# A graph layer on eight cores: a finer interleaving of three engines' orders, and the adjacency asked for one group of x earlier

## The diff under test

The adjacency's transfers wait for group 1 of x, not group 2. The helper generators of ScalarE and VectorE give way after each instruction, and the three programs list the steps one by one. `columns` is cut into `columns`, `inverses`, `weights_of` and `shift`, with semaphores of their own. On TensorE the weights' product stands ahead of the first transposes, the column sums are spread among the products of the groups, the idle products (17 before, 18 after) stand elsewhere, all in bank 6, and low parts are taken group by group.

```diff
-ADJ_AFTER = 2
+ADJ_AFTER = 1
...
@@ scalar
-            high(0)
-            squares(0)
-            for g in range(1, SPLIT):
-                high(g)
-                squares(g)
-                if g == SPLIT - 1:
-                    lengths(0)
-                keep_zT(g - 1)
+            high(0)
+            some(square_steps, 4)
+            high(1)
+            some(square_steps, 3)
+            keep_zT(0)
+            high(2)
+            keep_zT(1)
+            some(square_steps, 5)
+            high(3)
+            some(square_steps, 4)
+            lengths(0)
+            keep_zT(2)
...
+            keep_zT(5)
+            some(scale_steps, 1)
+            some(square_steps, 1)
+            some(scale_steps, 1)
             high(7)
-            corrections(0)
+            some(square_steps, 1)
+            some(scale_steps, 1)
             keep_zT(6)
+            some(scale_steps, 1)
+            some(square_steps, 1)
+            some(scale_steps, 1)
             lengths(1)
...
             mean_column(0)
-            corrections(6)
-            corrections(7)
-            mean_row(0)
+            some(scale_steps, 5)
             squared_probes(0)
             squared_probes(1)
+            some(scale_steps, 3)
+            mean_row(0)
+            some(scale_steps, 8)
...
@@ vector
             def prepare_vector():
                 dve.wait_ge(v_made, 1)
                 dve.tensor_copy(wg_s[:, 0:1], pV)
-                step(dve.tensor_copy(probe[:, 0:1], pV))
-                step(dve.tensor_tensor(rest[0][:, :], pV, probe[:, 0:1], ALU.subtract))
+                step.start(dve.tensor_copy(probe[:, 0:1], pV))
+                yield
+                step.end()
+                step.start(dve.tensor_tensor(rest[0][:, :], pV, probe[:, 0:1], ALU.subtract))
+                yield
+                step.end()
...
-            low(g - 1)
-            run(centre(g))
-            prepare_vector()
-            run(statistics(4), first)
+            low(2)
+            some(vector, 1)
+            some(stat_steps, 1)
+            some(centre_steps, 1)
+            some(vector, 1)
+            some(first, 1)
+            some(centre_steps, 1)
...
@@ tensor
             def sum_of_all(n):
+                pe.wait_ge(c_split, part(n) + 1)
+                pe.wait_ge(iq_ready, part(n) + 1)
...
-            def low_part(n, corrected):
-                pe.wait_ge(lo2_ready, corrected)
+            def low_part(n):
+                pe.wait_ge(lo2_ready, n + 1)
...
-            transposes(0)
             pe.wait_ge(w_in, 16)
             pe.matmul(pWa, waT_s, a2[:, 1:2], start=True, stop=True).then_inc(wa2_made, 1)
+            transposes(0)
+            idle_products(2)
             transposes(1)
             pe.wait_ge(wa2_ready, 1)
             pe.matmul(pV, wgT_s, wa2[:, :], start=True, stop=True).then_inc(v_made, 1)
             pe.matmul(pW2, wgT_s, wa_s, start=True, stop=True).then_inc(w2_made, 1)
+            pe.wait_ge(probe_ready, 1)
+            idle_products(1)
             transposes(2)
-            pe.wait_ge(probe_ready, 1)
             probes(0)
             probes(1)
             idle_products(2)
             transposes(3)
+            idle_products(2)
             probes(2)
-            idle_products(4)
             probes(3)
             transposes(4)
-            idle_products(1)
             maximum()
-            probes(4)
-            idle_products(1)
+            idle_products(4)
             transposes(5)
             pe.wait_ge(wsq_ready, 1)
             pe.matmul(pWsq, ones[:, :], wsq[:, :], start=True, stop=True).then_inc(wsq_made, 1)
             idle_products(3)
             high_part(0)
+            probes(4)
+            sum_of_all(0)
             probes(5)
-            idle_products(3, 7)
+            sum_of_all(1)
+            idle_products(1)
             transposes(6)
             transposes(7)
-            idle_products(3, 7)
             probes(6)
+            sum_of_all(2)
+            low_part(0)
+            idle_products(1)
             high_part(1)
+            idle_products(2)
             probes(7)
-            low_part(0, 1)
-            pe.wait_ge(c_split, 1)
-            for n in range(SPLIT):
-                sum_of_all(n)
+            sum_of_all(3)
             high_part(2)
             high_part(3)
-            low_part(1, 2)
-            pe.wait_ge(c_split, 2)
-            pe.wait_ge(iq_ready, 2)
-            for n in range(SPLIT, GROUPS):
-                last = sum_of_all(n)
-            last.then_inc(mean_made, 1)
+            sum_of_all(4)
+            sum_of_all(5)
+            sum_of_all(6)
+            low_part(1)
+            sum_of_all(7).then_inc(mean_made, 1)
             high_part(4)
+            low_part(2)
+            mean_products(0)
             high_part(5)
-            low_part(2, 3)
-            low_part(3, 4)
-            mean_products(0)
+            low_part(3)
+            low_part(4)
+            low_part(5)
             high_part(6)
-            low_part(4, 5)
+            high_part(7)
+            low_part(6)
...
-            low_part(5, 6)
-            high_part(7)
-            low_part(6, 7)
-            last_low()
+            low_part(7).then_inc(summed, 1)
             outputs(0)
```

More of the change, by code:

```diff
@@ L330, in weights_of, with scale @@
                 act.activation(pp[:, batch(b)], dd[:, batch(b)], ACT.Exp, bias=negD[:, :]).then_inc(p_ready, 1)
-            def scale(g, first, end):
+            def scale(g):
                 act.wait_ge(delta_ready, part(g) + 1)
                 act.wait_ge(iq_ready, part(g) + 1)
-                for t in range(g * GT + first, g * GT + end):
+                for t in range(g * GT, (g + 1) * GT):
                     last = act.activation(zlo2[:, t, :], zhi[:, t, :], ACT.Copy, scale=delta[:, t:t + 1])
[L337 to L341, removed]
+                    if t < (g + 1) * GT - 1:
+                        yield
+                last.then_inc(scaled, 1)
+                yield
             def squared_probes(b):
@@ L358, in mean_row, with each, some @@
                 act.activation(mW[0][:, :], pMW, ACT.Copy).then_inc(mW_kept, 1)
-            high(0)
-            squares(0)
-            for g in range(1, SPLIT):
-                high(g)
-                squares(g)
-                if g == SPLIT - 1:
-                    lengths(0)
-                keep_zT(g - 1)
+            def each(of, groups=range(GROUPS)):
+                for g in groups:
+                    yield from of(g)
+            def some(of, steps):
+                for _ in range(steps):
+                    next(of, None)
+            square_steps = each(squares, [g for g in range(GROUPS) if g not in DVE_SQUARES])
+            scale_steps = each(scale)
+            high(0)
+            some(square_steps, 4)
[9 more added lines that the diff above has]
+            keep_zT(2)
             roots(0)
@@ L370, in _ @@
             logarithms(0)
+            some(square_steps, 2)
             keep_zT(3)
-            squares(4)
+            some(square_steps, 2)
             high(5)
             keep_zT(4)
+            some(square_steps, 1)
             weights_of(0)
+            some(square_steps, 1)
             weights_squares()
-            squares(5)
+            some(square_steps, 2)
             high(6)
+            some(square_steps, 1)
             keep_zT(5)
-            squares(6)
+            some(scale_steps, 1)
+            some(square_steps, 1)
+            some(scale_steps, 1)
             high(7)
-            corrections(0)
+            some(square_steps, 1)
+            some(scale_steps, 1)
             keep_zT(6)
+            some(scale_steps, 1)
+            some(square_steps, 1)
+            some(scale_steps, 1)
             lengths(1)
@@ L545, in prepare_vector @@
                 dve.tensor_copy(wg_s[:, 0:1], pV)
-                step(dve.tensor_copy(probe[:, 0:1], pV))
-                step(dve.tensor_tensor(rest[0][:, :], pV, probe[:, 0:1], ALU.subtract))
-                step(dve.tensor_copy(probe[:, 1:2], rest[0][:, :]))
-                step(dve.tensor_tensor(rest[1][:, :], rest[0][:, :], probe[:, 1:2], ALU.subtract))
+                step.start(dve.tensor_copy(probe[:, 0:1], pV))
+                yield
+                step.end()
+                step.start(dve.tensor_tensor(rest[0][:, :], pV, probe[:, 0:1], ALU.subtract))
+                yield
+                step.end()
+                step.start(dve.tensor_copy(probe[:, 1:2], rest[0][:, :]))
+                yield
+                step.end()
+                step.start(dve.tensor_tensor(rest[1][:, :], rest[0][:, :], probe[:, 1:2], ALU.subtract))
+                yield
+                step.end()
                 dve.tensor_copy(probe[:, 2:3], rest[1][:, :]).then_inc(probe_ready, 1)
+                yield
                 dve.wait_ge(w2_made, 1)
@@ L554, in prepare_vector @@
                 dve.tensor_scalar(W2[:, 0:1], idf[:, 0:1], 1.0 / IC_SCALE, None, ALU.mult)
```

(171 more changed lines are left out.)

29 lines of the change are left out of this document (11 added, 18 removed).

## The program it belongs to

```python
def reference(x, adj, W_gcn, W_att, a_att):          # x [4096,128] f32, adj [4096,4096] i32
    h = jnp.maximum(_layernorm(x, axis=-1), 0.0)
    logx = logmap0(h, 1.0)                            # column 0 is 0; the rest h[:,1:] times a factor of the row
    Wx = logx[:, 1:] @ W_gcn
    h_in = logmap0(proj(expmap0(concat([0, Wx]), 1.0), 1.0), 1.0)
    h = h_in @ W_att
    e = h @ a_att[:F] + (h @ a_att[F:]).T             # the row's own term cancels in the softmax
    att = jax.nn.softmax(jnp.where(adj > 0, e, MASK_FILL), axis=1)
    emb = proj(jax.nn.elu(att @ h), 1.0)
    return x + expmap0(jax.nn.sigmoid(logmap0(emb, 1.0)), 1.0)
```

## Baseline

| | before |
|---|---|
| time, median of 3 runs | 62.23 us (62.09 to 62.31) |
| profiled execution, span of the slowest core | 59.9 us (cores 59.1 to 59.9) |
| the profiled execution's PE busy | 36.2 us, 60% |
| DVE busy | 43.9 us, 73% |
| ACT busy | 42.7 us, 71% |
| 3 to 13 us: DVE / ACT / PE busy | 8.93 / 7.47 / 4.53 us of 10 |
| 13 to 22 us | 8.96 / 8.63 / 7.47 us of 9 |
| 22 to 33.4 us | 11.11 / 10.58 / 10.75 us of 11.4 |
| 33.4 to 44.4 us | 8.21 / 6.51 / 10.88 us of 11 |
| 44.4 to 59.9 us | 6.72 / 8.24 / 2.54 us of 15.5 |

### One profiled run, no edit

One profiled execution on the slowest core, in us unless ns is written; L12 is line 12 of the kernel. 1 busy time (PEld: TensorE's weight loads), 2 busy tenths in 40 slices (PEclk: granted clock), 3 DMA queues, 4 the chain that ended last, 5 costly groups with the idle time before them and its releaser, 6 DMA issues.

```text
span 59.9 us, 1129 instructions; the slowest of 8 cores (59.1 to 59.9 us)
## 1 busy us (share of the span) xinstructions
PE 36.2 (60%) x307; PEld 20.5 (34%) x307; DVE 43.9 (73%) x208; ACT 42.7 (71%) x166; POOL 13.9 (23%) x37
## 2 busy tenths in 40 slices
PE   0000556958996699998999799999969500000000
PEld 0000554942614383473473364344427400000000
DVE  0069998999999999999999999997015992119400
ACT  2605799999999999999959899970044679993000
POOL 4300299800004000000041773068000000063000
PEclk9999999999999955899999999999999965555555
DMA  0699989999999999999999992000000000000330
GB/s 0 184 199 197 296 291 310 191 167 172 161 167 169 161 167 164 172 172 164 164 183 180 150 169 55 0 0 0 5 0 0 0 0 0 0 11 0 93 102 2
DMA packets 2889, 6.92 MB, mean 116 GB/s; under 512 B 320, under 2 KB 832, under 8 KB 2880
## 3 DMA queue, kind: packets, MB, share of 16 engines
q0 software_dynamic: 1152, 4.19, 43.8%
q1 hardware_dynamic: 1584, 2.49, 15.1%
q10 hardware_dynamic: 144, 0.13, 0.7%
HBM read 10.75 MB, written 0.26 MB: 184 GB/s over the span
## 4 chain that ended last, share of the span: by engine, by line
DVE 50%; PE 20%; ACT 14%; DMA 5%; issue 3%; DVEq 0%
PE bank L923 16%; DVE sb_z L514 9%; DVE sb_arena L533 7%; DVE sb_pairs L508 6%; DVE sb_arena L658 6%; DMA sb_xs<-x 5%; DVE sb_e L775 2%; ACT sb_decay L435 2%; ACT sb_arena L309 2%; ACT sb_decay L450 2%; ACT sb_arena L297 2%; ACT sb_zT L303 2%; DVE sb_res L815 1%; PE bank L929 1%; DVE sb_zlo L663 1%
## 5 line engine op out<-in xcount | busy, mean ns | idle before, releaser
L909 PE MATMUL bank<-sb_id,sb_arena 128*128 128x128 f16 x64 | 6.8, 275 | 7.7 <-DVE sb_arena L533 7.6
L336 ACT ACTIVATE sb_zlo<-sb_arena,sb_delta 128x128 f16<-128x128 f16 x32 | 9.8, 386 | 0.2 <-DVE sb_delta L652 0.2
L658 DVE TENSOR_SCALAR sb_arena<-sb_raw,sb_whi 128x512 f16<-128x512 bf16 x32 | 9.7, 337 | 0.0
L508 DVE BATCH_NORM_STATS2 sb_pairs<-sb_xs 128x6 f32<-128x256 f32 x16 | 6.4, 421 | 3.6 <-DMA sb_xs<-x 3.6
L923 PE MATMUL bank<-sb_arena 128*128 128x512 f16 x32 | 8.4, 394 | 0.2 <-DVE sb_arena L658 0.2
L909 PEld LDWEIGHTS bank<-sb_id,sb_arena 128*128 128x128 f16 x64 | 5.3, 124 | 9.2 <-issue 6.6
L309 ACT ACTIVATE sb_arena<-sb_z 128x127 f32<-128x127 f32 x28 | 8.2, 295 | 0.0
L303 ACT ACTIVATE sb_zT<-bank 128x1024 f16<-128x1024 f16 x8 | 8.0, 1005 | 0.0
L923 PE MATMUL bank<-sb_arena,sb_zlo 128*128 128x512 f16 x32 | 7.7, 379 | 0.3 <-DVE sb_zlo L663 0.3
L514 DVE TENSOR_SCALAR sb_z<-sb_xs,sb_pairs 128x128 f32<-128x128 f32 x32 | 7.8, 281 | 0.0
L297 ACT ACTIVATE sb_arena<-sb_z 128x512 f16<-128x512 f32 x8 | 5.0, 622 | 3.1 <-DVE sb_z L514 3.1
(11 more groups left out here) (136 smaller groups left out, 66.2 us busy)
## 6 DMA issues: line engine op xcount, KB each, us to landing
sb_raw<-adj POOLq DMA_DIRECT2D x8, 512.0 KB, 17.5
sb_xs<-x SPq DMA_DIRECT2D x7, 256.0 KB, 6.2
sb_w_all<-weights SPq DMA_DIRECT2D x1, 257.0 KB, 5.3
out<-sb_res SPq DMA_DIRECT2D x2, 128.0 KB, 2.8
sb_xs<-x ACTq DMA_DIRECT2D x1, 128.0 KB, 3.0
sb_xs<-x SPq DMA_DIRECT2D x1, 128.0 KB, 2.8
```

Source lines behind the costliest of these rows:

```text
L336: last = act.activation(zlo2[:, t, :], zhi[:, t, :], ACT.Copy, scale=delta[:, t:t + 1])
L508: dve.bn_stats(pairs[:, k, :], pair(xs, k, 0)).then_inc(stats_ready, 1)
L658: dve.tensor_scalar(mask[:, t, :], raw[:, t, :], 0.0, whi[:, t:t + 1], ALU.is_gt, ALU.mult).then_inc(masks_ready, 1)
L909: last = pe.transpose(pZT[g % 2][:, n * P:(n + 1) * P], split[:, g * GT + k, half, :], id16[:, :])
```

## Forecast, written ahead of the run

The prediction took TensorE's products from 33.4 to 44.3 us to set the end, beginning when VectorE delivers the second weights. Sum: 62.2 - 0.6 - 0.8 + 0.3 = 61.1 us, range 60.1 to 62.4 us.

## Measured

Slower: a run takes 2.9% more time than it did.

| | before | after |
|---|---|---|
| time, median | 62.22 us (62.09 to 62.31) | 63.98 us (63.79 to 64.40) |
| ratio | | 1.029, 95% interval 1.0246 to 1.0335 |
| profiled execution, span of the slowest core | 59.9 us | 61.6 us |
| spans of the eight cores | 59.1 to 59.9 us | 59.9 to 61.6 us |

The change makes the kernel 2.9% slower; I had forecast 61.1 us.

A forecast was written before the change was run, and what follows sets the result against it.

The forecast's parts named there:

- TensorE is only in the way from the second weights on, 33.4 to 44.3 us: TensorE's products run almost without a gap there and set the end; VectorE, busy from 3.6 us, sets when they begin.
- the way to the other side: Earlier adjacency slows x and the weights by about a microsecond, early stalls, colder TensorE clock: 62.9 us; chance of slower 0.17.
- First transposes 1.4 us later, hidden by ScalarE, 0.3 us: First transposes, now behind the weights' product, start about 1.4 us later; ScalarE hides most, loss charged 0.3 us.
- VectorE asks for v earlier, within the same 0.3 us: Early in the kernel, v is made later while VectorE asks for it earlier; covered by the 0.3 us loss.
- Filling the gaps between dependent operations, 0.8 us: On VectorE, about ten dependent pairs cost 0.21 us against 0.08 us; filling most holes gains 0.8 to 1.2, taken 0.8 us.
- Column sums moved ahead of the second weights into gaps of TensorE, 0.6 us: Column sums of groups 4 to 6 move ahead of that wait: three quarters of 0.78 us, gain 0.6 us.
- The adjacency asked for earlier is worth nothing, and could at worst slow the weights: Asked for some 2 us before 7.09 us, it no longer holds up the last masks; worth nothing by itself.

## Looking back

### Why the prediction was wrong

The forecast was 61.1 us (60.1 to 62.4 us), faster; the kernel took 63.98 us against 62.22 us.

**The main cause is TensorE's new list: put alone into the kernel before, it takes the time from 62.27 us to 63.73 and 64.29 us.** The new lists of VectorE and ScalarE, put alone into it, take it to 63.12 us. TensorE's list puts work that nobody is waiting for, or that is not ready yet, ahead of work that the others wait for, in two places. The first transposes stand behind the product with the weights and start at 9.1 us instead of 6.6 us; with this one line put back the changed kernel is 1.2% slower than the kernel before instead of 2.9% (63.13 us instead of 63.98 us). And between 20 and 33 us idle products, sums and masked products stand ahead of the transposes and probes of groups 6 and 7. On cores where a product of 512 columns takes 0.43 us there, instead of 0.22 us, these come up to 1.9 us late, and ScalarE and VectorE wait. The time is that of the slowest core, and in each profiled execution of this list in the changed kernel some of the eight cores were slow there. In the kernel before such a core lost nothing: with a granted clock of 0.51 between 22 and 24 us its sums ended at 44.20 us, against 44.30 us on one with 1.00.

The slow products themselves come with the new list too. In the changed kernel all eight cores are at the low clock between 22 and 24 us, in the kernel before two of eight, and with TensorE's old list in the changed kernel none. Three of the eight stay at it from 20 to 26 us, and these are the late ones, with spans of 61.0 to 61.6 us; the five that are back at full speed by 24.6 us have spans of 59.9 to 60.3 us, not far above the 59.1 to 59.9 us of the kernel before, where no core is at the low clock between 24.6 us and the end of the sums. So over 1 us of the loss goes with the longer stretch at the low clock. Ahead of it TensorE is busy for 5.37 to 6.58 us of the 9 us from 13 to 22 us, depending on the core, and for 6.78 to 7.92 us in the kernel before; on the slowest core five idle products start there instead of eight. That their new places let the clock fall is likely from this, but no run moved them alone, and how much of so long a stretch the old list would have absorbed isn't tested either.

**The second cause is that VectorE's new list uses the weights before they have landed.** It has them at about 7.9 us, in the old list at 10.0 us. With TensorE's old list in the changed kernel, 63.30 us, the second weights follow the copy of the weights' product by 24.2 us on each of the eight cores, and that copy comes anywhere from 8.1 to 9.7 us. Each removed alone leaves most of the loss: 63.30 us with TensorE's old list, and 63.32 us with the weights used one group later and the first transposes put back, but the rest of TensorE's new list kept. With TensorE's whole old list and the weights used one group later the changed kernel took 62.76 us. The two don't add up, since each is a chain and the later one counts.

Point by point:

- *TensorE is only in the way from the second weights on, 33.4 to 44.3 us.* This is the step that failed. The prediction let VectorE alone, busy without rest from 3.6 us on, set when the second weights come, and the changes of TensorE's list ahead of them had no price but the 0.3 us for the first transposes. The runs showed that this list, changed alone, costs 1.5 to 2.0 us, and on its slowest core VectorE waited 1.50 us for TensorE's probes at 31 to 33 us. A colder clock stood only in the way to the other side, tied to the earlier adjacency, while the page before already showed a granted clock of 0.5 in two of its 40 slices between 21 and 24 us.
- *First transposes 1.4 us later, hidden by ScalarE, 0.3 us.* Mis-sized. They came 2.5 us later on the slowest core, as the product ahead of them itself began at 8.70 us instead of 7.49 us, when the weights had landed; ScalarE waited 1.68 us for them. Putting them back was worth 0.85 us by the medians, and 1.1 us by the ratios (1.0116 instead of 1.029).
- *VectorE asks for v earlier, within the same 0.3 us.* Mis-sized. The prediction saw the earlier request and gave it no price of its own. The two copies that need the weights and their product had moved ahead by a group, and they waited 0.70 and 0.53 us on the slowest core.
- *Filling the gaps between dependent operations, 0.8 us.* Mostly wrong in size. The gaps are filled, and with TensorE's old list behind it the changed VectorE list takes 10.6 us from the first weights to the second instead of 11.0 us, 0.4 us less. But ahead of the first weights the changed kernel waits for ScalarE's root (0.42 us), and with both causes removed the second weights are ready at 32.7 us on the median core against 32.8 us before. A filled gap is worth something only where the next input is there.
- *Column sums moved ahead of the second weights into gaps of TensorE, 0.6 us.* This didn't happen. On each of the eight cores all 32 products with the column sums of the last four groups still start behind the second weights, TensorE has no gap there, and the chain holds 0.91 us of them against 0.78 us before. What the new order saves is TensorE's wait of 0.33 us for the first correction, which sums now fill: from the second weights to the end of the sums it is 11.23 us, 11.48 us before. Even these 0.25 us need the new lists of both engines: it is 11.84 us with TensorE's old list behind VectorE's new one, and 11.9 us with TensorE's new list behind VectorE's old one.
- *The adjacency asked for earlier is worth nothing, and could at worst slow the weights.* The transfer of the weights did get longer, 6.5 us against 5.3 us, but I gave this as the strongest way to lose, and it isn't the cause: alone it took the kernel before to 62.36 us (ratio 1.0034, 0.9999 to 1.0070), and undone in the changed kernel it left 63.67 us (ratio 1.0235, against 1.029, with overlapping intervals). The Trainium skill, "DMA: Bandwidth & Descriptors", the section on queues, rings and completion order, says that each DMA engine takes turns between the queues that have work for it, packet by packet. By that, more adjacency in flight makes every other transfer longer; the two durations of the weights agree with it; the order of the packets themselves no run here shows.

What is left open: 0.5 us (ratio 1.0071, 1.0040 to 1.0102) remain with both causes removed. In that kernel the second weights come as early as before, and the sums end about 0.3 us later, as TensorE's old list needs 11.84 us behind the second weights with VectorE's new list ahead of it; which step of the late lists of VectorE and ScalarE does it was not tried. What the idle products cost by their place alone isn't measured either: without 8 of them the clock fell and the time rose to 65.54 us.

### What to carry to other kernels

When an engine's list is reordered, look for each instruction that another engine waits for, and ask what now stands ahead of it and how long that takes at the slowest rate that the trace has shown for the engine, not at the usual one. An interleaving that leaves no slack is tuned for one core's timing; with eight cores the worst arrival of a transfer and the worst clock set the time, so compare the spans of all cores and not only the profiled one. Work that nobody waits for, idle products above all, belongs behind the pieces that others need; but when it is moved, look at the granted clock and the length of a product again, since both changed here with the place and number of idle products.

### What the runs showed that I had not expected

- Removing work made TensorE slower for 12 us: without 8 idle products the granted clock was 0.50 from 22 to 34 us on the slowest core, and the kernel lost 1.6 us against the changed one.
- A granted clock of 1.00 in a window can mean that the trace has no record of the clock there. On one core shown with 1.00 between 20 and 24 us, four idle products took 1.91 us, as on cores with 0.50; its first record of the clock begins at 25.12 us, and from there on its products are short. On another core of the same execution the four took 1.03 us. The length of a known product is the surer sign.
- The arrival of the same 257 KB of weights differs between the cores of one execution: with TensorE's old list in the changed kernel, VectorE's copy behind it came from 8.11 to 9.70 us.
- The kernel before was nearly immune to all of this: its sums end between 44.06 and 44.44 us on all eight cores, although two cores had the low clock between 22 and 24 us. One had it from 20.5 to 24.0 us, the other from 21.1 to 24.5 us.
